# Retention in plain float32 on 64x64 tiles, batch after batch, with the first batch's tail woven into the second batch's steps

**Profiler page.** How to read it: one execution, slowest core, us unless ns; L and a number is a source line. 1 busy time by engine, 2 the same in 40 slices (tenths; PEclk the granted TensorE clock), 3 DMA queues, 4 the chain that set the end, 5 groups by cost and what they waited for, 6 DMA issues and landing times.

```text
span 507.5 us, 15548 instructions
## 1 busy us (share of the span) xinstructions
PE 461.0 (91%) x6860; PEld 294.2 (58%) x6860; DVE 215.0 (42%) x443; ACT 243.0 (48%) x351; POOL 49.5 (10%) x48
## 2 busy tenths in 40 slices
PE   4999479896895999999999999999999999999971
PEld 3744446774674555565666567656665676556631
DVE  6775645684646532112333232423152306231646
ACT  3100214443332555565665566566656565656541
POOL 1000030010203000001300130013001300040010
PEclk9999757997998899999999999999999999999997
DMA  8943333200001000000000000000000000000000
GB/s 297 314 141 97 108 94 101 76 5 3 1 4 46 1 3 1 1 3 1 1 3 9 3 1 2 10 1 3 1 10 1 2 3 10 3 1 1 10 2 9
DMA packets 14656, 17.57 MB, mean 35 GB/s; under 512 B 4016, under 2 KB 12608, under 8 KB 14528
## 3 DMA queue, kind: packets, MB, share of 16 engines
q1 hardware_dynamic: 14528, 16.59, 10.7%
q0 software_dynamic: 64, 0.00, 0.0%
HBM read 16.00 MB, written 0.59 MB: 33 GB/s over the span
## 4 chain that ended last, share of the span: by engine, by line
PE 76%; DVE 9%; issue 9%; POOL 3%; ACT 2%; DMA 1%; SPq 0%; ACTq 0%; DVEq 0%; POOLq 0%
PE ps L798 25%; PE ps L817 24%; PE ps L528 3%; PE ps L361 2%; PE ps L614 2%; POOL stat L320 2%; PE ps L659 2%; PE ps L362 2%; PE ps L770 2%; PE ps L436 2%; PE ps L761 2%; PE ps L724 1%; PE ps L867 1%; DVE xs L399 1%; DMA plain<-w_plain 1%
## 5 line engine op out<-in xcount | busy, mean ns | idle before, releaser
L1446 ACT ACTIVATE big<-ps 128x768 f32<-128x768 f32 x216 | 175.0, 811 | 120.9 <-PE ps L798 119.6
L798 PE MATMUL ps<-big,x_t 64*64 64x384 f32 x1728 | 187.0, 485 | 0.3 <-DVE mid L1203 0.3
L817 PE MATMUL ps<-big,mid 64*64 64x384 f32 x1728 | 185.8, 482 | 0.0
L817 PEld LDWEIGHTS ps<-big,mid 64*64 64x64 f32 x1728 | 82.2, 133 | 57.1 <-issue 22.4
L798 PEld LDWEIGHTS ps<-big,x_t 64*64 64x64 f32 x1728 | 76.9, 133 | 42.0 <-issue 13.9
L320 POOL TENSOR_TENSOR stat<-stat 128x3 f32<-128x3 f32 (+2 forms) x13 | 16.3, 1255 | 400.6 <-DVE stat L392 400.6
L1197 DVE COPY big<-ps 128x384 f32<-128x384 f32 x24 | 13.4, 557 | 93.2 <-PE ps L761 93.2
L1405 ACT ACTIVATE mid<-ps,small 128x1152 f32<-128x1152 f32 (+7 forms) x18 | 16.0, 889 | 20.9 <-DVE small L1134 18.6
L355 POOL TENSOR_TENSOR big<-small,big 128x24 f32<-128x24 f32 x5 | 20.8, 4164 | 28.4 <-DVE big L1256 28.4
L436 PE MATMUL ps<-plain,xs 128*128 128x128 f32 x54 | 11.2, 361 | 13.4 <-DVE xs L399 10.1
L659 PE MATMUL ps<-mid 64*64 64x64 f32 x816 | 19.6, 237 | 4.1 <-DVE mid L1113 4.0
(11 more groups left out here) (163 smaller groups left out, 469.6 us busy)
## 6 DMA issues: line engine op xcount, KB each, us to landing
big<-w_route SPq DMA_DIRECT2D x64, 128.0 KB, 2.0
mid<-gamma_t SPq DMA_DIRECT2D x8, 512.0 KB, 8.3
raw<-x_stack SPq DMA_DIRECT2D x4, 256.0 KB, 3.9
big<-w_factors SPq DMA_DIRECT2D x1, 832.0 KB, 14.7
out<-raw SPq DMA_DIRECT2D x6, 96.0 KB, 1.8
plain<-w_plain SPq DMA_DIRECT2D x1, 521.5 KB, 5.7
big<-w_stack SPq DMA_DIRECT2D x1, 292.0 KB, 2.9
big<-w_late SPq DMA_DIRECT2D x1, 256.0 KB, 3.1
```

The source lines that it names most:

```text
L798: m = pe.matmul(ps[k * D:(k + 1) * D, o:o + CH], x, g_ring[u % GR][hd * D:(hd + 1) * D, :], start=True, stop=True)
L817: m = pe.matmul(ps[hd * D:(hd + 1) * D, o:o + CH], v, pe_ring[r * D:(r + 1) * D, n % RING, hd, :], start=first, stop=last, skip_group_chec ...
L1446: act.activation(pe_ring[:, n % RING, :, :], ps[:, o:o + 2 * BANK].rearrange("p (h t) -> p h t", h=2)[:, :, 0:CH], ACT.Tanh, scale=0.5 * f ...
```

**Timings so far.**

| what | value |
|---|---|
| time, median of 3 runs | 512.98 us (512.51 to 513.7) |
| profiled execution: time / span | 509.48 us / 507.5 us |
| TensorE matmul busy over the span | 461.0 us (91%) |
| VectorE busy / ScalarE busy over the span | 215.0 us (42%) / 243.0 us (48%) |
| mean granted TensorE clock | 0.958 |
| TensorE busy, 0 to 50 us | 42.49 us, granted clock 1.00 |
| TensorE busy, 50 to 62 us | 7.04 us, granted clock 0.84 |
| TensorE busy, 75 to 90 us | 14.52 us, granted clock 0.76 |
| TensorE busy, 105 to 130 us | 20.29 us, granted clock 0.86 |

**Computes.**

```python
B, T, D = 2, 1024, 64          # two batches of 1024 image tokens
q = x @ Wq + bq
k = x @ Wk + bk
v = x @ Wv + bv
scores = einsum('btd,bsd->bts', q, k)
retained = einsum('bts,bsd->btd', gamma * scores, v)
y = retained @ Wo + bo
h = where(y >= 0, y, prelu_a * y)
h = concatenate([h, text_embedding(x_txt)], axis=1)     # 1024 + 128 tokens
h = h + attention(layernorm(h))   # softmax over the queries; "layer c" below
h = h + routed_ffn(layernorm(h))  # layer d
h = h + head_attention(layernorm(h))  # layer e
h = h + moe(layernorm(h))         # layer f
```

**Change tried.**

- Queries, keys, values and scores are computed in plain float32 on 64x64 quarters of the array; the splits into high and low parts are gone. The two halves of a batch's queries lie in the two halves of the rows.
- The values' bias and the output's bias are added by matmuls with a matrix whose first row is ones.
- The steps go over the eight j of batch 0, then over those of batch 1. The score ring has two pairs of banks where it had three, and the ring of gated scores has three buffers where it had four.
- The queries, keys and values of batch 1 are computed inside the steps of batch 0. The text embedding goes there too.
- Batch 0's output projection, slope and layer norm, and the products of later layers' weights, stand inside the steps of batch 1. Batch 1's own output projection stands behind the transposes of batch 0, and its layer norm between the first steps of layer c.
- The loads are issued in another order, with the constants in two parts, and the late routed weights wait for the last retention step.

Buffers are moved to fit. The host side lays x out in halves, stores the projection weights once in each half of the rows, and reorders the constants. The core of the diff, with lines that are only removed left out where the section above shows them:

```diff
-            sp.dma_start(raw2[:, 0:W_CV], w_stack[:, 0:W_CV]).then_inc(s("w_first_in"), 16)
-            for c in range(4):
-                sp.dma_start(raw1[:, c * BANK:(c + 1) * BANK], x_stack[c]).then_inc(s(f"x_in{c}"), 16)
-            sp.dma_start(plain[:, :], w_plain).then_inc(s("plain_in"), 16)
+            sp.dma_start(wa, w_stack[:, 0:W_CV]).then_inc(s("w_first_in"), 16)
+            sp.dma_start(xa[:, 0, :], x_stack[0]).then_inc(s("x_in0"), 16)
+            sp.dma_start(plain[:, K_EARLY:NK], w_plain[:, K_EARLY:NK]).then_inc(s("plain_in"), 16)
             sp.dma_start(idx[:, :], ids).then_inc(s("ids_in"), 16)
+            sp.dma_start(gamma[:, 0, :], gamma_t[0]).then_inc(s("gamma_in0"), 16)
+            sp.dma_start(xa[:, 1, :], x_stack[1]).then_inc(s("x_in1"), 16)
+            sp.dma_start(poly[:, :], w_poly).then_inc(s("poly_in"), 16)
+            for j in range(1, JI):
+                sp.dma_start(gamma[:, j, :], gamma_t[j]).then_inc(s(f"gamma_in{j}"), 16)
             sp.dma_start(route_row[:, :], route).then_inc(s("route_in"), 16)
-            for j in range(JI):
-                sp.dma_start(gamma[:, j, :], gamma_t[j]).then_inc(s(f"gamma_in{j}"), 16)
-            sp.dma_start(w_cd[:, :], w_stack[:, W_CV:W_FR]).then_inc(s("w_rest_in"), 16)
             sp.dma_start(factors, w_factors).then_inc(s("factors_in"), 16)
             sp.dma_start(br[:, :], w_br).then_inc(s("small_in"), 16)
-            sp.dma_start(poly[:, :], w_poly).then_inc(s("small_in"), 16)
             sp.dma_start(route_all[:, :], route.broadcast_to([EXPERTS, GROUPS])).then_inc(s("small_in"), 16)
+            sp.dma_start(w_cd[:, :], w_stack[:, W_CV:W_FR]).then_inc(s("w_rest_in"), 16)
+            sp.dma_start(plain[:, 0:K_EARLY], w_plain[:, 0:K_EARLY]).then_inc(s("plain_rest_in"), 16)
...
+            def a_key_query(b, key_bank, query_bank):
+                pe.wait_ge(s(f"x_in{b}"), 16)
+                if b:
+                    pe.wait_ge(s("q_dve"), 1)
+                    pe.wait_ge(s("q_act"), 1)
+                    a_query(b, query_bank)
+                    pe.wait_ge(s("q_act"), 3)
+                    a_key(b, key_bank)
+                else:
+                    a_key(b, key_bank)
+                    a_query(b, query_bank)
+            def a_key(b, bk):
+                for r in range(2):
+                    for k in range(2):
+                        m = pe.matmul(ps[k * D:(k + 1) * D, (bk + r) * BANK:(bk + r + 1) * BANK],
+                                      wa[r * D:(r + 1) * D, W_AK:W_AK + D], xa[r * D:(r + 1) * D, b, :], start=True, stop=True)
+                    m.then_inc(s("a_k"), 1)
+            def a_query(b, bk):
+                for r in range(2):
+                    pe.matmul(ps[r * D:(r + 1) * D, (bk + r) * BANK:(bk + r + 1) * BANK], wa[r * D:(r + 1) * D, W_AQ:W_AQ + D],
+                              xa[r * D:(r + 1) * D, b, :], start=True, stop=True).then_inc(s("a_q"), 1)
+            def a_value(b, bk):
+                for i in range(JI // 2):
+                    for r in range(2):
+                        row, o = slice(r * D, (r + 1) * D), (bk + r) * BANK + i * D
+                        for k in range(2):
+                            m = with_bias(ps[k * D:(k + 1) * D, o:o + D], xa[row, b, i * P + k * D:i * P + (k + 1) * D],
+                                          wa[row, W_AV:W_AV + D], K_BVA, row)
+                m.then_inc(s("a_v"), 1)
...
+            def a_scores(n):
+                b, j = n // JI, n % JI
+                if n == 0:
+                    pe.wait_ge(s("k_act"), 1)
+                    pe.wait_ge(s("q_act"), 1)
+                    pe.wait_ge(s("q_dve"), 1)
+                if n == 1:
+                    pe.wait_ge(s("va"), 1)
+                if n == JI // 2:
+                    pe.wait_ge(s("k_dve"), 1)
+                if n == JI:
+                    pe.wait_ge(s("k_act"), 2)
+                if n >= 2:
+                    pe.wait_ge(s("pa"), n - 1)
+                for r in range(2):
+                    o = (as_bank[n % 2] + r) * BANK
+                    for k in range(2):
+                        m = pe.matmul(ps[k * D:(k + 1) * D, o:o + BANK], ka[r * D:(r + 1) * D, b, j * P + k * D:j * P + (k + 1) * D],
+                                      qa[r * D:(r + 1) * D, b, :], start=True, stop=True)
+                m.then_inc(s("a_s"), 1)
+            def a_pv(n):
+                b, j = n // JI, n % JI
+                if n == 0:
+                    pe.wait_ge(s("k_dve"), 1)
+                if n == JI:
                     pe.wait_ge(s("va"), 2)
...
+                    pe.wait_ge(s("h1t"), 1)
+                pe.wait_ge(s("pa"), n + 1)
+                for r in range(2):
+                    o = (4 + 2 * b + r) * BANK
+                    for k in range(2):
+                        m = pe.matmul(ps[k * D:(k + 1) * D, o:o + BANK], va[r * D:(r + 1) * D, b, j, :],
+                                      pa[n % RA][r * D:(r + 1) * D, k * BANK:(k + 1) * BANK], start=(j == 0), stop=(j == JI - 1),
+                                      skip_group_check=True)
+                m.then_inc(s("a_pv"), 1)
+            def a_out(b):
+                pe.wait_ge(s("ret"), b + 1)
+                for i in range(JI // 2):
+                    for r in range(2):
+                        row, o = slice(r * D, (r + 1) * D), (4 + 2 * b + r) * BANK + i * D
+                        for k in range(2):
+                            dst = ps[k * D:(k + 1) * D, o:o + D]
+                            pe.matmul(dst, ret[row, b, 0, i * P + k * D:i * P + (k + 1) * D], plain[row, K_WOA:K_WOA + D],
+                                      start=True, stop=False, skip_group_check=True)
+                            pe.matmul(dst, ret[row, b, 1, i * P + k * D:i * P + (k + 1) * D], plain[row, K_WOA:K_WOA + D],
+                                      start=False, stop=False, skip_group_check=True)
+                            m = pe.matmul(dst, plain[row, K_ROW0:K_ROW0 + D], plain[row, K_BOA:K_BOA + D], start=False, stop=True,
+                                          skip_group_check=True)
+                m.then_inc(s("a_y"), 1)
+            pe.wait_ge(s("w_first_in"), 16)
+            a_key_query(0, 4, 6)
+            pe.wait_ge(s("plain_in"), 16)
+            a_value(0, 0)
             a_scores(0)
...
             a_scores(1)
+            for n in range(ASTEPS):
+                a_pv(n)
+                if n + 2 < ASTEPS:
+                    a_scores(n + 2)
+                if n == 0:
+                    a_key_query(1, 6, 6)
+                if n == 2:
+                    pe.wait_ge(s("k_act"), 2)
+                    a_value(1, 6)
+                if n == 4:
                     pe.wait_ge(s("powers"), 4)
...
+                    pe.wait_ge(s("va"), 2)
                     for b in range(B):
...
+                        m = pe.transpose(ps[0:TURNS * DEGS, 6 * BANK + b * P:6 * BANK + (b + 1) * P],
                                          powers[:, b, :, :].rearrange("p t k -> p (t k)"), ident)
                     m.then_inc(s("b_tr"), 1)
...
+                if n == 5:
+                    pe.wait_ge(s("powers_t"), 1)
+                    pe.wait_ge(s("poly_in"), 16)
                     for b in range(B):
...
+                        m = pe.matmul(bank(7, b * D, (b + 1) * D), powers_t[:, b, :], poly[:, :], start=True, stop=True)
+                    m.then_inc(s("b_emb"), 1)
+                if n == JI:
+                    a_out(0)
+                if n == JI + 4:
+                    pe.wait_ge(s("a_relu"), 2)
+                    pe.wait_ge(s("factors_in"), 16)
+                    pe.matmul(bank(4, 0, P), factors[:, M_CQ:M_CQ + P], factors[:, M_CK:M_CK + P],
+                              start=True, stop=True).then_inc(s("c_merge"), 1)
+                    pe.wait_ge(s("d_onehot"), 1)
+                    for l in range(LAYERS):
+                        m = pe.matmul(bank(5, l * GROUPS, (l + 1) * GROUPS), br[:, l * HID:(l + 1) * HID], onehot[:, :],
+                                      start=True, stop=True)
+                    m.then_inc(s("d_bp"), 1)
+                if n == JI + 6:
+                    pe.wait_ge(s("cm"), 1)
+                    for i in range(HEADS):
+                        m = pe.matmul(bank(4, i * D, (i + 1) * D), factors[:, M_EV + i * P:M_EV + (i + 1) * P],
+                                      factors[:, M_EO + i * D:M_EO + (i + 1) * D], start=True, stop=True)
+                    m.then_inc(s("e_merge"), 1)
+                    pe.wait_ge(s("d_bias"), LAYERS)
+                    for i in range(HEADS):
+                        m = pe.matmul(bank(5, i * D, (i + 1) * D), factors[:, M_EQ + i * P:M_EQ + (i + 1) * P],
+                                      factors[:, M_EK + i * D:M_EK + (i + 1) * D], start=True, stop=True)
+                    m.then_inc(s("e_merge"), 1)
             def c_project(b, u, bk):
...
-            pe.wait_ge(s("merged"), 1)
```

(180 more changed lines are left out.)

140 lines of the change are left out of this document (40 added, 100 removed).

**Forecast.** TensorE was taken to bound the kernel up to 50 us, then the chain of bias, slope, norm and power on VectorE and GpSimd. Sum: 512.98 - 7 (way to layer c) - 3 (inside it) = 503 us, range 496 to 510.

**Effect.** The edit saved 1.4% of the run time.

| | kernel before | changed kernel |
|---|---|---|
| median, 4 runs each | 512.75 us (510.16 to 513.7) | 504.13 us (502.42 to 506.38) |
| ratio, 95% interval | | 0.9864 (0.9817 to 0.9911) |
| profiled execution, span | 507.5 us | 504.4 us |
| mean granted clock in it | 0.958 | 0.967 |

The change makes the kernel faster. The medians differ by 8.6 us; the ratio times 512.75 gives 7.0 us, with 4.6 to 9.4 us inside its interval. The profiled execution of the changed kernel is the slowest of its four (506.38 us), and that of the kernel before (509.48 us) is faster than all four runs of its comparison, so the two traces show only 3.1 us. They are read here for where the time goes, stage by stage.

The account below looks back on a forecast made before the run.

Parts of the forecast that it names:

- the steps themselves don't get cheaper: Retention loop: 1.03 us per 512-column group, two j's 4.13 us where 3.91 were needed, 31 us for thirty remaining products.
- The front: Before the loop: without the splitting, the first product with values comes at 13 us, not 22.
- terms of 5, 2.5 and 4.3 us: Inside the loop: batch 1's projections about 5 us, output projection and text 2.5, merges 4.3.
- The new wait: Inside the loop: batch 0's norm waits for ScalarE before a gamma product, about 3.4 us without TensorE work.
- The end of the steps: End of the loop: near 59 us, later than before, with batch 0's norm done by then.
- the way to a slower kernel: In the loop: waits bring clock 0.50, products about 2 us for half of it, near 516 us; slower by over 0.2%: 0.09.
- the 7 us up to layer c: Between loop and layer c: transposes and projections follow at once, first scores near 66 us, not 72.96, 7 us won.
- Layer c was forecast 3 us shorter: In layer c: TensorE at 2.4 GHz is worth 5 us, batch 1's norm on VectorE takes back about 2.

Follow-up runs that it names:

- the early square: Changed kernel with only ScalarE's order changed, batch 0's square for the norm ahead of the copies of the merged products: 498.27 us, ratio 0.9784 to the kernel before.
- the wait filled: Changed kernel with three groups of unused 512-column products on TensorE in the wait at the thirteenth step: 504.33 us, ratio 0.9881 to the kernel before.

**Why the prediction was right, and which of its steps were not.**

The forecast was 503 us (496 to 510), and 504.13 us was measured. Direction and size hold, but several terms were mis-sized with opposite signs, and that they nearly cancelled is luck. In the profiled execution the gain ahead of layer d was 4.2 us where the sum had 10; the timed medians lie 8.6 us apart.

- **The main cause of the gain: retention itself is shorter.** With the change but with batch 0's tail put back behind the steps, the last product with values ends at 44.02 us, where it ended at 49.96 us before, layer d's input starts 7.3 us sooner (114.87 against 122.13 us), and the timed ratio is 0.9873, the same as the whole change's 0.9864. So the gain doesn't need the weaving. What the 5.9 us are made of is worked out from rows, as no run put back the old products. The cheaper products are the largest part: 32 groups of 0.86 us make 27.5 us where eight times 3.91 us were 31.3, so 3.8 us. The other 2.1 us are everything else up to that point, such as projections, copies and loads.
- **The step that failed: "the steps themselves don't get cheaper".** The prediction took 1.03 us for a group of 512 columns on four quarters, by scaling layer c's 1.29 us for 640 columns. The group took 0.86 us. The 640 columns are one block of 512 and one of 128; if the 512 took 0.86 us, the short block took 0.43, so time doesn't go in proportion to columns. Thirty products were thus put 5.1 us too long. The Trainium skill, page "TensorEngine Tiling (Array Packing)", section "Key Properties", says that different tiles can run weight loads and matmuls in parallel. The trace agrees: eight records with a mean of 619 to 660 ns each end in 0.86 us.
- **The front.** The first product with values was forecast at 13 us instead of 22, because the splitting is gone, and came at 11.58 us. VectorE's share of the splitting is a small part of these 10.7 us. With the early square and the projections of both batches ahead of the steps, as in the kernel before, that product starts at 17.40 us instead of 11.72, so 5.7 us are the order of the batches. In the kernel before without VectorE's low parts it starts 1.2 us sooner, and with the constants in one load 0.33 us later than in two. By subtraction 3.5 us are left, which were not taken apart. Starting sooner is not gained in full, since batch 1's projections then stand inside the steps: having them there was worth 3.1 us in a trace, some 1.7 us of it by the clock (and a timed ratio of 0.9784 against 0.9798 doesn't confirm it).
- **The other work inside the steps** was put too short. It had terms of 5, 2.5 and 4.3 us, 11.8 in all. With the square ahead of the copies there was no long wait and the clock stayed at 1.00; there the products with values ran from 11.72 to 52.18 us, 40.5 us, of which thirty groups of 0.86 us are 25.8. So 14.7 us were other work and small gaps, 2.9 us more than the terms.
- **The new wait.** VectorE's norm of batch 0 behind ScalarE's copies was forecast at 3.4 us and was 3.3 us. With the square ahead of those copies, and nothing else changed, the product starts at 44.67 and not 47.83 us, and the kernel took 498.27 us.
- **The end of the steps, forecast at 59 us, came at 58.71 us for the wrong reason.** The front was 1.4 us shorter and the products 5.1 us cheaper, but the other work took 2.9 us more, and from 47.8 to 58.7 us the granted clock was 0.68 on average, which costs 10.9 times 0.32, or 3.5 us of full speed. The prediction had such a fall only as the way to a slower kernel, near 516 us (its own terms, fifteen products 0.97 us longer each, give 517.6).
- **The weaving.** It was to win most of the 7 us up to layer c. As built it won nothing: with the wait in it, the first scores came at 66.96 us; with the tail behind the steps, at 65.01 us; woven without the wait, at 59.73 us.
- **Layer c was forecast 3 us shorter and was 1.8 us longer.** From the first scores to layer d's input the kernel before took 49.2 us, at 0.50 for its first 9 us, of which TensorE was busy for 8.6, so full speed could give at most 4.3 us there. The changed kernel took 51.0 us, with 0.81 in its first 9 us. With the early square the clock was 1.00 from 60 to 80 us (0.94 over the whole layer, 0.85 before), and it still took 50.2 us. So a higher clock alone doesn't shorten these steps: in that kernel TensorE was busy for only 14.96 of those 20 us. Its chain there, with batch 1's copies behind one another on ScalarE and ahead of the exponential (L1475), which the next scores wait for:

```profile
71.90 0.60 PE ps L431 x4
72.52 0.59 ACT x_t L443
73.16 0.34 PE ps L431
...
73.69 1.32 ACT mid L1475 x2
...
75.05 0.77 PE ps L669 x8
```

  That VectorE's norm of batch 1 and these copies cost the 4 to 5 us between forecast and measurement is argued from the chain; no run took them out.
- **What stays open: the clock's share.** Executions with nearly the same mean granted clock lie closer together than the medians: the kernel before took 508.5 us at 0.965, the changed kernel 506.38 us at 0.967, with the tail behind the steps 503.81 us at 0.967, and with the early square 502.88 us at 0.965. So about 2 us of the changed kernel's gain are there at the same clock, 4 to 5 us without its weaving and wait, and the rest goes with a higher clock: its four executions had 0.967 to 0.978, and the 19 of the kernel before that were timed with the experiments 0.949 to 0.965. Whether the change raised the clock, and where, no trace shows, as its one traced execution is the one at 0.967. The early square won 5.9 us by medians, 4.1 us by the ratios, whose intervals overlap, and 3.5 us at like clock, where the wait is 3.2. The wait isn't the only cause of a fall either: with the wait filled the kernel took 504.33 us, and with the constants in one load and no wait the clock fell too. What decides about the fall was not found.

The sum had 7 us from the way to layer c and 3 us inside it. In the trace it was 6.0 us and -1.8 us, and timed 7.0 us in all by the ratio.

**What to carry to other kernels.**

When work is woven into a loop, follow each engine's whole queue: a 0.68 us square that stood behind two copies held one gamma product, and with it TensorE, for 3.3 us, and with the fall of the clock behind it took back all that the weaving won. Take the cost of a product from rows of the same shape, not from a mixture of blocks scaled by columns. Before a higher clock is put into a sum, look whether the stage waits for TensorE at all: layer c took 50.2 us at a mean clock of 0.94 where it had taken 49.2 us at 0.85. Compare executions at like clock, too, before a gain is put down to the work: of 7 us by the ratio about 2 were left here.

**What the runs showed of the hardware that was not expected.**

- The granted clock fell to 0.50 with TensorE busy without a gap. From 42 to 58 us, with the early square and the constants in one load, it was busy 16 of 16 us, and the clock was 1.00 in the first half and 0.57 in the second; with the same order of work about 0.3 us sooner, and the constants in two loads, it stayed at 1.00. The Trainium skill, page "TensorE: Matmul & The Clock Gate", section "What's actually happening", says that the throttled state is the default and that activity releases it. The fall in the kernel before fits that: TensorE had no work from 57.1 to 65.7 us, and the clock was 0.50 from 60 to 75 us. The fall at 50.5 us doesn't, as no idle time stands before it from 42 us on.
- Executions of one kernel differ with the clock: the early square took 496.74 us at a mean of 0.981 and 502.88 us at 0.965, and the changed kernel 502.42 us at 0.978 and 506.38 us at 0.967. One trace of each kernel can mislead by more than the effect; milestones ahead of the first fall, such as the first product with values at 11.56 to 11.74 us in four kernels with the same front, agree within 0.2 us.
- Plain float32 on four quarters was faster than the split float32r form with 128 rows: the scores of two steps took 1.72 us against 2.04 us (43.87 to 45.91 us in the kernel before). The products with values, plain float32 in both kernels, took 1.72 against 1.87 us.
